# Stages of a four-layer cross-attention kernel joined without all-engine waits, products of the context moved between them

### What does this kernel compute?

```python
# L0: x += attn(LN(x) -> q, ctx -> k, v; mask_bf1);  x += gelu_tanh(LN(x) @ fc_w) @ proj_w
# L1: q from x, k and v from concat(ctx, x) with mask_ik0; x = MLP block over the attention
# L2: twice: h = layer_norm(x); x += cross_attention(h, ctx)
kh = jnp.concatenate([kh, jnp.broadcast_to(bias_k, (b, 1, H, K))], axis=1)
vh = jnp.concatenate([vh, jnp.broadcast_to(bias_v, (b, 1, H, K))], axis=1)
logits = jnp.einsum('bhqk,bthk->bhqt', qh, kh) / scale
weights = jax.nn.softmax(logits, axis=-1)
ctx = jnp.einsum('bhqt,bthk->bqhk', weights, vh).reshape(b, q_len, H * K)
return ctx @ wo + bo
# then x = x + gelu(LN(x) @ w_fc1 + b_fc1) @ w_fc2 + b_fc2
# L3: self attention, cross attention, MLP, each on a layer norm of x
```

### What does the change do?

The waits of all engines for all at the ends of stages are gone; each step waits for what it reads or overwrites. Buffers are laid out anew so that those of the next stage lie over ones that are done early. Products of layer 2 and layer 3 that need only the context (keys of heads 0 and 1, values of turn 0, keys and values of L3c stream 0) are issued ahead of and between the last steps of the stage before. The features of x are transposed, drained and cut by stream. VectorE instead of GpSimd normalises x in stages A and C. The first loads come in another order, with the attention weights and the rows in pieces. Both step lists are new orders of the same steps with the new ones added. The amount of arithmetic is the same.

```diff
+HEADS = [(j, head) for j in (1, 2) for head in range(H)]
+TURNS = [(j, turn) for j in (1, 2) for turn in range(NP_)]
...
+BANKS = {("q", 0): (0, 1), ("k", 0): (2, 3), ("q", 1): (6, 7), ("k", 1): (4, 5)}
+
+AHEAD = (2, 3, 4)
+
+LO_ON_POOL = {(2, 0), (2, 1), (2, 2)}
...
+        self.wide = sb("wide", [P, 2 * B * S])
         self.ms = sb("ms", [P, 2, 1, S])
-        self.mc = self.hT_all[:, :, :].rearrange("p n (b s) -> p n b s", s=S)
-        self.raw = {f"{n}{k}": sb(f"raw {n}{k}", [P, C, HK]) for n in "qk" for k in range(2)}
-        self.raw["v"], self.raw["o"] = sb("raw v", [P, C, 2 * HK]), sb("raw o", [P, 2, D])
+        self.mc = self.wide[:, :].rearrange("p (n b s) -> p n b s", n=2, s=S)
+        self.ctx_raw = self.wide[:, :].rearrange("p (b d) -> p b d", b=B)
+
+        self.raw_all = sb("raw", [P, 4 * C * HK + 2 * C * 2 * HK])
...
+            self.bcT, self.bhT = parts("cT", [P, C, B * S]), parts("hT", [P, C, B * S])
+            self.kT = [s2(f"kT{k}", [P, B * S]) for k in range(2)]
+            self.cut = {n: parts(n, [P, 2, self.raw[n].shape[-1]]) for n in ("q0", "q1", "k0", "k1", "v")}
             self.vv = s2("v", [P, B, 2 * HK])
+            self.bv = s2("bv", [P, H * HK])
+            self.qT = [s2(f"qT{k}", [P, B * S]) for k in range(2)]
             self.btiles = [s2(f"tile{k}", [P, B * S]) for k in range(2)]
             self.bPT = s2("PT", [P, 2, 2, BANK])
+            self.cut["o"] = parts("o", [P, 2, D])
             self.bOT = [parts(f"OT{k}", [P, B * S]) for k in range(2)]
-            self.bmax, self.own, self.sum, self.brec = (s2(n, [P, 2, B]) for n in ("max", "own", "sum", "rec"))
-            self.bv = s2("bv", [P, H * HK])
-            self.bcol, self.bvcol = s2("bcol", [P, 2, 2]), s2("bvcol", [P, 2])
-            self.nbn, self.nmv, self.nve, self.nrstd = ([s2(n + str(k), shape) for k in range(2)] for n, shape in (
-                ("bn", [P, 6 * G]), ("mv", [P, G, 2]), ("ve", [P, G]), ("rstd", [P, G])))
-        self.nxn = [t[:, :].rearrange("p (b d) -> p b d", b=G) for t in self.btiles]
+        self.nxn = [self.btiles[k // 2][:, k % 2 * SB * D:(k % 2 + 1) * SB * D].rearrange("p (b d) -> p b d", b=SB) for k in range(NS)]
+        self.nh = [self.qT[k // 2][:, k % 2 * C * T:(k % 2 + 1) * C * T].rearrange("p (c t) -> p c t", c=C) for k in range(NS)]
...
+    ctx_parts 1, weights_of 0, down L1 2 1 7, parts 1, stats L1 out 2 0, keep 0, up L1 3 0 4, stats L1 out 2 1, xn L1 out 2 0, ctx_parts 0, up L1 3 2 7,
+    value_weights, weights_of 1, value_bias, xn L1 out 2 1, up L1 3 4 5, up L1 3 6 7, keys_of 0, turn_in L1 out 0 7, down L1 3 0 4, down L1 3 1 3,
+    parts 0, stats L1 out 3 0, turn_in L1 out 2 1, stats L1 out 3 1, xn L1 out 3 0, keep 2, keys_of 1, xn L1 out 3 1, values_of 0, turn_in L1 out 3 7,
+    parts 3, queries_of 0, keep 3, parts 2, values_of 1, values_of 2, queries_of 1
...
+    output 0, stats M2 mlp 0 0, stats M2 mlp 0 1, xn M2 mlp 0 0, xn M2 mlp 0 1, output 1, output 2, stats M2 mlp 2 0, turn_in M2 mlp 0 4,
+    stats M2 mlp 1 0, stats M2 mlp 2 1, stats M2 mlp 1 1, output 3, xn M2 mlp 2 0, xn M2 mlp 1 0, up M2 0 0 0, xn M2 mlp 2 1, xn M2 mlp 1 1, up M2 0 2 1,
+    stats M2 mlp 3 0, up M2 0 4 7, residual M2 mlp 1, up M2 0 6 1, residual M2 mlp 0, turn_in M2 mlp 1 0, turn_in M2 mlp 2 5, down M2 0 0 3,
+    stats L3s in 0 0, down M2 0 1 4, stats L3s in 0 1, xn L3s in 0 0, stats M2 mlp 3 1, up M2 2 0 1, xn L3s in 0 1, xn M2 mlp 3 0, up M2 1 0 4,
...
+            elif what == "keys_of":
+                project_heads(1, "k", a[0])
+            elif what == "values_of":
+                values_ahead(1, a[0])
+            elif what == "queries_of":
+                project_heads(1, "q", 0, a)
+            elif what == "output":
+                output(2, NP_ - 1, a[0], a[0])
+        return do
...
+    def project_heads(j, kind, head, halves=(0, 1)):
+        wt, src = m.cut[f"{kind}{1 - head % 2}"], {"q": m.bhT, "k": m.bcT}[kind]
+        event, banks = (j, kind, head), BANKS[kind, head % 2]
+        pe.wait_ge(s["wlo_made"].sem, s["wlo_made"].at(event))
+        if event == (1, "k", 0):
+            for c in range(C):
+                pe.wait_ge(s["lo_made"].sem, s["lo_made"].at((1, "c", c)))
+        for n in halves:
+            if (kind, head) == ("q", 0):
+                for k in (2 * n, 2 * n + 1):
+                    on = "lo_made_pool" if (j, k) in LO_ON_POOL else "lo_made"
+                    pe.wait_ge(s[on].sem, s[on].at((j, "h", k)))
+            claim(banks[n], "bq_drained" if kind == "q" else "bk_drained", event)
             for c in range(C):
...
+    for j, turn in TURNS:
+        last = turn == NP_ - 1
+        if turn == 0:
+            project_heads(j, "q", 1)
+            scores_of(j, 0, 0)
+            values_of(j, 0, 3, 5)
+            scores_of(j, 0, 1)
+            project_heads(j, "q", 2)
+            turn_weights(j, 0, 0)
+            project_heads(j, "k", 2)
+            weigh_heads(j, 0, 0)
+            turn_weights(j, 0, 1)
+            weigh_heads(j, 0, 1)
+            continue
+        scores_of(j, turn, 0)
+        output(j, turn - 1, 0, 4)
+        output(j, turn - 1, 1, 5)
+        project_heads(j, "q", 2 * turn + 1)
+        project_heads(j, "k", 2 * turn + 1)
+        output(j, turn - 1, 2, 6)
+        output(j, turn - 1, 3, 7)
+        scores_of(j, turn, 1)
+        for n in range(4):
+            values_of(j, turn, n, 4 + n)
+        turn_weights(j, turn, 0)
+        if not last:
+            project_heads(j, "q", 2 * turn + 2)
+        elif j == 1:
+            project_heads(2, "k", 0)
+        else:
+            two("k", "L3c", 0, 0, 2)
+        weigh_heads(j, turn, 0)
+        turn_weights(j, turn, 1)
+        if not last:
+            project_heads(j, "k", 2 * turn + 2)
+        weigh_heads(j, turn, 1)
+        if last and j == 1:
+            project_heads(2, "k", 1)
             for n in range(4):
-                values(j, turn, n)
-            turn_weights(j, turn, 0)
-            if turn < NP_ - 1:
-                project(j, "q", 1, 2 * turn + 2, (0, 1))
-            weigh(j, turn, 0)
-            turn_weights(j, turn, 1)
-            if turn < NP_ - 1:
-                project(j, "k", 1, 2 * turn + 2, (2, 3))
-            weigh(j, turn, 1)
-        for n in range(4):
-            output(j, NP_ - 1, n, n)
-        if j == 1:
-            for n in range(B // SB):
-                if n % NG == 0:
-                    pe.wait_ge(s["nxn_made"].sem, s["nxn_made"].at((("N", n // NG), G - 1)))
-                features(("N", n), m.nxn[n // NG][:, n % NG * SB:(n % NG + 1) * SB, :], 4 + n, ("ACT", "DVE")[n % 2])
-            s.end("N", "PE", "turned")
-            wait_for_all(pe, s, "N")
-    s.end("B", "PE", "o_projected")
-    wait_for_all(pe, s, "B")
-    held.clear()
-
-
-    pe.wait_ge(s["w_c_loaded"].sem, 16 * (NP_ - 2))
-    stage("C", m.Cs, layers_of(m, "L3s", "L3c"), units_two(m), order(ORDER_TWO))
-    s.end("C", "PE", "down_projected")
-
-
-def wait_for_all(e, s, stage):
-    for engine in ("PE", "ACT", "DVE", "POOL"):
-        sem, value = s.end_of(stage, engine)
-        e.wait_ge(sem, value)
+                output(1, turn, n, n)
+            for n in range(NS):
+                pe.wait_ge(s["nxn_made"].sem, s["nxn_made"].at((n, SB - 1)))
+                features(("N", n), m.nxn[n], 6 + n % 2, "ACT")
+                if n < 2:
+                    values_ahead(2, n)
+                elif n == 2:
+                    project_heads(2, "q", 0, (0,))
+            values_ahead(2, 2)
+            project_heads(2, "q", 0, (1,))
+        elif last:
+            two("v", "L3c", 0, 0, 5)
+    for step in order(ORDER_TWO):
+        two(*step)
...
+        def normalise(name, of, k, b):
+            event = (name, of, k, b)
+            rstd = part.rstd[k][:, b:b + 1]
+            dve.wait_ge(s["rstd_made"].sem, s["rstd_made"].at(event))
+            if (name, of) == ("L1", "mlp"):
+                i = dve.tensor_scalar(part.xn[k][:, b, :], part.xb[k][:, b, :], rstd, None, ALU.mult)
+            else:
+                i = dve.tensor_scalar(part.xn[k][:, b, :], m.x(k)[:, b, :], part.mv[k][:, b, 0:1], rstd, ALU.subtract, ALU.mult)
+            i.then_inc(s["xn_made"].sem, s["xn_made"].mark(event))
...
+    def lower_part(j, k, h):
+        dve.wait_ge(s["hi_made"].sem, s["hi_made"].at((j, "h", k)))
+        dve.tensor_tensor(m.bhT[1][:, :, k * T:(k + 1) * T], h[:, :, :], m.bhT[0][:, :, k * T:(k + 1) * T], ALU.subtract).then_inc(
+            s["lo_made"].sem, s["lo_made"].mark((j, "h", k)))
...
+    def next_xn(k):
+        x = m.x(k)
+        dve.wait_ge(s["rstd_made"].sem, s["rstd_made"].at(("N", k)))
+        for b in range(SB):
+            dve.tensor_scalar(m.nxn[k][:, b, :], x[:, b, :], m.nmv[k][:, b, 0:1], m.nrstd[k][:, b:b + 1], ALU.subtract, ALU.mult).then_inc(
+                s["nxn_made"].sem, s["nxn_made"].mark((k, b)))
...
+            output(1, turn, 0)
+            next_stats(0)
+            for k in range(1, NS):
```

(222 more changed lines are left out.)

771 lines of the change are left out of this document (371 added, 400 removed).

### Where does the old version spend its time?

How to read it: one execution, slowest core, us unless ns; L and a number is a source line. 1 busy time by engine, 2 the same in 40 slices (tenths; PEclk the granted TensorE clock), 3 DMA queues, 4 the chain that set the end, 5 groups by cost and what they waited for, 6 DMA issues and landing times. The chain is left out here.

```text
span 1144.8 us, 20155 instructions
## 1 busy us (share of the span) xinstructions
PE 1064.5 (93%) x7794; PEld 927.8 (81%) x7794; DVE 747.2 (65%) x1162; ACT 570.6 (50%) x1236; POOL 605.7 (53%) x603
## 2 busy tenths in 40 slices
PE   5999999999959999999956999999995999988999
PEld 4777887788749999999945999999995887776787
DVE  5888778787365666766555666667664167888860
ACT  4898787787222232223222232322232477878872
POOL 6545543565564433443325444334425398999981
PEclk8999999999979999999987999999997999999999
DMA  9000000000032222211020111011100000000000
GB/s 357 20 1 2 1 1 1 1 1 2 1 126 77 65 65 74 68 45 55 19 101 28 38 37 29 29 38 38 33 18 1 1 1 2 1 1 1 11 11 19
DMA packets 33207, 40.66 MB, mean 36 GB/s; under 512 B 2047, under 2 KB 31193, under 8 KB 31321
## 3 DMA queue, kind: packets, MB, share of 16 engines
q1 hardware_dynamic: 33113, 39.38, 10.4%
HBM read 38.32 MB, written 1.05 MB: 34 GB/s over the span
## 5 line engine op out<-in xcount | busy, mean ns | idle before, releaser
L1241 POOL TENSOR_TENSOR B tile<-B tile,B rec 128x1024 f32<-128x1024 f32 x32 | 60.7, 1897 | 209.9 <-DVE B rec L914 209.9
L1172 POOL TENSOR_TENSOR A tile<-A tile,A rec 128x1024 f32<-128x1024 f32 x48 | 90.4, 1894 | 113.9 <-DVE A rec L787 113.9
L1080 ACT ACTIVATE B own<-B max 128x8 f32<-128x8 f32 x32 | 6.7, 210 | 195.1 <-DVE B tile L902 195.1
L1039 ACT ACTIVATE A tile<-A tile,A min 128x128 f32<-128x128 f32 (+1 forms) x256 | 92.4, 454 | 1.2 <-DVE A min L780 1.1
L418 PE MATMUL psum<-C hT,weights 128*128 128x256 f32 x352 | 84.2, 393 | 1.6 <-ACT C hT L988 1.6
L988 ACT ACTIVATE B kT<-psum,B bcol 128x1024 f32<-128x1024 f32 x32 | 35.7, 1114 | 98.5 <-PE psum L584 98.5
L418 PE MATMUL psum<-A hT,weights 128*128 128x256 f32 x352 | 82.5, 383 | 0.9 <-ACT A hT L988 0.6
L935 DVE TENSOR_TENSOR x_all<-x_all,psum 128x512 f32<-128x512 f32 x64 | 42.6, 683 | 58.8 <-PE psum L639 58.8
L1039 ACT ACTIVATE C tile<-C tile,C min 128x128 f32<-128x128 f32 x256 | 77.0, 393 | 6.3 <-DVE C min L780 6.3
L418 PEld LDWEIGHTS psum<-C hT,weights 128*128 128x128 f32 x352 | 68.2, 197 | 13.4 <-ACT C hT L988 3.0
L418 PEld LDWEIGHTS psum<-A hT,weights 128*128 128x128 f32 x352 | 65.0, 190 | 14.6 <-issue 4.9
(11 more groups left out here) (228 smaller groups left out, 3166.4 us busy)
## 6 DMA issues: line engine op xcount, KB each, us to landing
weights<-in_weights_c SPq DMA_DIRECT2D x6, 1024.0 KB, 6.2
raw q<-in_wq SPq DMA_DIRECT2D x32, 128.0 KB, 2.6
raw k<-in_wk SPq DMA_DIRECT2D x32, 128.0 KB, 2.9
raw v<-in_wv SPq DMA_DIRECT2D x16, 256.0 KB, 2.5
raw o<-in_wo SPq DMA_DIRECT2D x16, 256.0 KB, 2.8
weights<-in_weights_a SPq DMA_DIRECT2D x1, 3072.0 KB, 21.4
weights<-in_weights_a SPq DMA_DIRECT2D x1, 2048.0 KB, 14.3
B bv<-in_bv SPq DMA_DIRECT2D x2, 1024.0 KB, 4.7
```

The source lines that it names most:

```text
L1039: i = act.activation(of_head, of_head, ACT.Exp, bias=part.min[:, u % 4, h:h + 1], scale=-1.0)
L1172: pool.tensor_tensor(tile(u, ly.nk), tile(u, ly.nk), part.rec[:, u % 4, 0:ly.per].unsqueeze(2).to_broadcast([P, ly.per, ly.nk]), ALU.mult) ...
L1241: pool.tensor_tensor(tv, tv, m.brec[:, h, :].unsqueeze(2).to_broadcast([P, B, S]), ALU.mult).then_inc(s["normalised"].sem, s["normalised"] ...
```

### How fast was the old version?

| | |
|---|---|
| median of 3 | 1145.59 us (1145.07 to 1145.64) |
| profiled execution, its span | 1146.06 us, 1144.8 us |
| PE busy | 1064.5 us (93%) |
| VectorE / ScalarE / GpSimd busy | 747.2 / 570.6 / 605.7 us |
| granted TensorE clock, mean | 0.971 |
| TensorE busy in us 0 to 13, and 13 to 30 | 3.23 us, 14.03 us |
| TensorE busy in us 30 to 300 | 267.1 us |
| TensorE idle in us 300 to 315, 330 to 345, 560 to 580, 620 to 700 and 855 to 870, together | 14.3 us |
| TensorE idle in us 885 to 1145 | 15.3 us |

### What did the forecast say?

TensorE was taken to bound the kernel, busy 1064.5 of 1144.8 us. Seams 30, clock 8, layer 3 6 and start 4 make 48 us off 1145.6: 1097.6, taken as 1097 us, between 1077 and 1118 us.

### Did it help?

Change in run time: -3.9%.

The changed kernel takes 1101.18 us (median of 4, 1095.99 to 1105.08) against 1145.33 us; the ratio is 0.9612, with a 95% interval of 0.9583 to 0.9642. Its profiled execution took 1098.16 us, with a span of 1096.9 us. Its four executions differ more than those of the kernel before, and their times go with the mean granted clock: 0.997 in the fastest, 0.991 in the two slowest.

A forecast was written before the change was run, and what follows sets the result against it.

The forecast's parts named there:

- Idle time at the seams: Around the ends of the stages: 30 of about 49 us of TensorE's seam idleness should go, filled by context products.
- The clock: In four windows around the stage ends: 8 of 10 us lost to TensorE's lowered granted clock should go with the idleness.
- The start: At the kernel's start: the earlier context and split weight loads should be worth 4 us.
- Layer 3: In layer 3, GpSimd is busiest; taking 24 normalisations of 1.22 us off it should give back some 6 us.
- the strongest case against the forecast: New lists fit engines worse, VectorE limits, in-order queues stall TensorE in stages A and C by 55 us: 1153 us; slower 0.03.

### Why was the prediction right, and which of its terms were not?

The prediction was 1097 us, between 1077 and 1118; measured were 1101.18 us, 44 us less than before. The main cause of the outcome is the one it named: the gaps of TensorE at the three ends of stages. With the context products moved behind the gaps and the waits of all engines put back the kernel took 1131.58 us, so these two together are worth 30.4 of the 44 us. The products alone are worth 20.4 us (1121.58 us without them), the absence of the waits alone 13.6 us (1114.82 us with them). That the sum came out so close is luck in part: terms that were too small made up for one of the wrong sign. On the profiled spans the idle time at the seams gave 38.1 us, the busy time 13.0 and the start 2.6, while the rest of stages A and C cost 5.8, which makes 47.9 us; the medians differ by 44.2 us, as the profiled execution was among the faster ones of the changed kernel.

**Idle time at the seams: 30 us were expected to go, 38 went.** The windows there hold 49.5 us of idle time before and 11.4 us after. That something stays was right: TensorE still waits 2.6 us for a low part of the features and up to 1.7 us for the evened weights of the first turn. What was underrated is how little of one stream's chain of steps TensorE still waits for once products, transposes and halves of the query projection are set between them. Its waits for the normalised streams and their low parts between the attentions, before (from 560 to 625 us) and after (from 540 to 600 us; waiting engine and line, releaser, us in total, times, longest):

```profile
PE psum L410 <- DVE B tile L840: 10.8, 2, 5.5
PE psum L584 <- DVE B hT lo L879: 5.4, 1, 5.4
...
PE psum L640 <- POOL B hT lo L1390: 2.6, 1, 2.6
...
PE psum L640 <- DVE B hT lo L932: 0.6, 1, 0.6
...
PE psum L459 <- DVE B tile L950: 0.2, 1, 0.2
```

**The clock: 8 us were expected, 13.0 us came.** The same 7794 matmuls took 1064.5 us at a mean clock of 0.971 before and 1051.5 us at 0.994 after. In the kernels with parts of the change undone they took 1054.1 us at 0.989, 1056.4 us at 0.986, 1059.2 us at 0.979 and 1063.5 us at 0.977, so the busy time goes with the clock. The estimate weighed only four windows. The clock's loss reached further: before, from 885 to 900 us, TensorE was busy for 14.95 us, without a gap to speak of, and still had 0.89 of full speed, right behind 15 us of which it had idled 8.7:

```profile
870.00:885.00 15.00, 6.34 (x32) 5.23 (x31) 7.19 (x26) 2.30 (x3) 10.67 (x15) 0.65 0.00 0
885.00:900.00 15.00, 14.95 (x66) 12.73 (x65) 1.86 (x7) 5.17 (x12) 7.38 (x8) 0.89 0.00 1
```

(Window, PE busy, PEld, VectorE, ScalarE and GpSimd busy, granted clock, DMA share and GB/s.) The grant has two levels, 1.2 and 2.4 GHz, so 0.65 is a mean of both. The Trainium skill, "TensorE: Matmul & The Clock Gate", "Part 1: The HAM clock gate", says that the throttled state is the default and that activity releases it. The rows of the seams agree: those with 16 to 19 of 20 us busy have 0.91 to 1.00. The row of the start does not: it has 1.00 for the first 13 us, with 5.80 us busy in the changed kernel. That row is doubtful, as eight matmuls of one form took 3.62 us from 9.79 us on and 1.89 us from 32.49 us on. With products behind the seams and the waits back, two windows of 20 us between the attentions fell to 10.9 and 15.9 us busy and a clock of 0.76.

**The start: 4 us were expected, 2.6 us came** (12.7 us of idle time in the first 30 us, 10.1 after).

**Layer 3: 6 us were expected to be won, about 5 us of idle time were added.** This step failed. The argument was that GpSimd was the busiest engine there (57.23 of 60 us in one window) and that taking 24 normalisations of 1.22 us off it would give TensorE time. In the last 259.8 us TensorE idled 15.1 us before and 20.7 us after; in one window of 60 us it idles 9.6, and VectorE is busy for 57.23. The move alone did the same: in the kernel before, with nothing changed but VectorE normalising, TensorE idled 20.5 us in the last 259.8 us. What TensorE waits for in the changed kernel, from 838 us on:

```profile
PE psum L459 <- DVE C xn L826: 7.8, 6, 3.0
PE psum L560 <- ACT C PT L1158: 2.1, 4, 1.1
PE psum L587 <- DVE C OT L779: 1.8, 1, 1.8
```

(Waiting engine and line, releaser, us in total, times, longest.) Load was moved from a full engine to one that this filled, and the normalisations took VectorE longer than the 0.40 us that one of them can take. Some of them in stage C (DVE L826), with GpSimd's work beside them and one wait of TensorE, from the timelines of the changed kernel (start us, us, operation):

```profile
890.33 4.75 POOL L1301 TENSOR_TENSOR C tile<-ms,C tile 128x1024 f32<-128x1024 f32 x2 [1.36 <-DVE C tile L858]
893.14 2.10 DVE L826 TENSOR_SCALAR C xn<-x_all,C mv,C rstd 128x256 f32<-128x256 f32 x1
...
920.54 0.40 DVE L826 TENSOR_SCALAR C xn<-x_all,C mv,C rstd 128x256 f32<-128x256 f32 x1
...
970.58 4.72 POOL L1301 TENSOR_TENSOR C tile<-ms,C tile 128x1024 f32<-128x1024 f32 x2 [0.21 <-DVE C tile L858]
972.91 2.54 DVE L826 TENSOR_SCALAR C xn<-x_all,C mv,C rstd 128x256 f32<-128x256 f32 x1
...
986.59 4.76 POOL L1301 TENSOR_TENSOR C tile<-wide,C tile 128x1024 f32<-128x1024 f32 x2
987.51 5.26 DVE L826 TENSOR_SCALAR C xn<-x_all,C mv,C rstd 128x256 f32<-128x256 f32 x3
...
992.82 0.66 PE L459 MATMUL psum<-ident,C xn 128*128 128x128 f32 x4 [2.99 <-DVE C xn L826]
```

TensorE's longest wait for a normalisation, 2.99 us, stands right behind the row of three that took 5.26 us. The same 128x256 normalisation takes 0.40 us where GpSimd has no large operation under way as it starts, and 2.10 and 2.54 us where two of 2.4 us each run back to back. Both end close to the end of GpSimd's second one: 893.14 + 2.10 = 895.24 against 890.33 + 4.75 = 895.08, and 972.91 + 2.54 = 975.45 against 970.58 + 4.72 = 975.30. The mean of the 32 in stage C is 1.01 us, that of the 24 alike in stage A 0.61 us. The Trainium skill, "Advanced Engine Details and Errata", "VectorE Performance Modes", says that the second SBUF port of VectorE is shared with GpSimd, and that instructions of VectorE that use two ports and those of GpSimd block each other. The durations on VectorE agree with that; that this instruction uses two ports, the trace does not show.

**What the assignment is worth depends on the order of the steps.** The prediction gave it a value of its own. In the new lists, normalising on GpSimd costs 35.8 us (1136.99 us), of which the profiled spans place some 24 behind the start of the last scores of the second attention and 14 ahead of those of the first; in the old lists, normalising on VectorE costs 12.6 us (1157.88 us instead of 1145.32), though it takes 74 us of work off GpSimd. The old lists put a normalisation right behind its statistics, so that VectorE stood waiting for GpSimd's reciprocal root 12.0 us in the last stretch, and TensorE's waits for the score tiles that VectorE drains rose from 0.3 to 9.1 us. With GpSimd's 1.23 us and its queue at the places of the new lists, TensorE waited 29.9 us for normalisations in stage C. The changed kernel with the old list of stage C took 1108.24 us, and its VectorE waited 11.2 us for the root again, against 2.7 us. So the strongest case against the forecast, lists and in-order queues that do not fit each other, names a real mechanism: it costs 13 to 36 us when half of the change is made.

What stays open: no run shows how much of layer 3's loss is VectorE's load and how much its longer normalisations beside GpSimd. And 14.4 us of the gain remain with the products behind the seams and the waits back. Of these 12.4 us lie ahead of the last scores of the first attention. The start's 2.6 us and the order of the first turn, in which TensorE stood for 4.5 us at the score products before and not afterwards, are among them by the traces; the loads, the work by stream, the list of stage A and the first turn were not tried one by one.

### What carries over to other kernels?

At a seam, first look for work that needs none of the new data: here two key projections and three value products per attention, with one key and one value product of the next layer, were worth 20 us, more than the 14 us of removing the waits of all engines. Count the clock with the gaps, also behind them: it gave back 13 us on top of 35 us of idle time. An engine's share of busy time doesn't price a move of work between engines; ask what each in-order queue will wait for at the new place, since the move that belongs to a gain of 44 us cost 13 us with the old order of steps.

### What did the runs show of the hardware?

A VectorE tensor_scalar from SBUF to SBUF, 128x256 in fp32, took 0.40 us when no large GpSimd operation was under way as it started, and up to 2.54 us when it started while GpSimd ran tensor_tensor operations of 2.4 us back to back; it ended about 0.15 us after one of them. Behind a shorter one it was shorter too: 1.35 us from 921.38 us on, beside a GpSimd operation of 1.26 us from 921.32 us on. GpSimd's own operations kept their length (1.90 us for the evening of weights before, 1.92 us after). The changed kernel's executions spread over 9 us, those of the kernel before over 2 us in the same comparison, and the spread goes with the granted clock (0.997 at 1095.99 us, 0.991 at 1105.08 us).
